# Edge sort by one-pass products in spans of 28 tiles, keys split as 256 by 196, and four neighbouring nodes per partition

### Which function is being tuned?

```python
h = relu(layernorm(x))
# layer 0: attention over edges, then a GRU cell
s = leaky_relu(bn(concat(h[src], h[dst]) @ W_align.T + b_align))
attn = exp(s - seg_max(s, src)[src]) / (segment_sum(e, src)[src] + 1e-8)
context = elu(segment_sum(attn * bn(h[dst] @ W_att.T + b_att), src))
x = x + gru(context @ W_ih.T, h @ W_hh.T, h)
# layer 1: two GIN convolutions
h = batchnorm(relu(layernorm(x)))
for W1, W2 in ((W1a, W1b), (W2a, W2b)):
    agg = segment_sum(h[src], dst, num_segments=50000)
    h = relu(batchnorm((h + agg) @ W1 + b1))
    h = relu(h @ W2 + b2)
x = x + h
```

### Which lines change?

Node rows are loaded and stored with four neighbouring nodes in each partition, where a partition held four nodes 128 apart. The transposes hT and yT are kept in DRAM group by group, as one contiguous row of 4 KB in each partition. The keys follow: the partition of a node is bits 2 to 8 of its number, its column the group times 4 plus the two low bits.

In the sort the column is halved: its lowest bit joins the row mask, now 256 wide as two halves of 128, and 196 columns are left. The table of places is held as a multiple (`coarse`, rounded by adding and subtracting 1.5 x 2^31) plus a remainder in PSUM, each small enough for products in the one-pass type; every 28 tiles (7 groups) the two are summed, rounded and seeded anew. The places and the score term lie side by side in one table of 392 columns, so four one-pass products give both. The products of a list go to two PSUM banks in turn. Only the edges by source are scattered in the sort; those by destination are scattered in the gate phase, two tiles a group, and read back in order after it. In the last group of the in phase the statistics are taken in four pieces, of 84 valid nodes each.

```diff
@@ -697,23 +697,21 @@
 
 def rows_dma(eng, dram, sbuf, g, dm, is_tail, sem, store=False):
 
-    def move(d, s, inc):
-        eng.dma_start(*((d, s) if store else (s, d))).then_inc(sem, inc)
-    if not is_tail:
-        move(dram[bass.ds(g * ROWS, ROWS), :].rearrange("(k p) c -> p k c", p=P), sbuf[:, :, :], 32)
-        return
-    n = len(dm.TAIL) - 1
-    assert n >= 1
-    move(dram[g * ROWS:g * ROWS + n * P, :].rearrange("(k p) c -> p k c", p=P), sbuf[:, 0:n, :], 16)
-    move(dram[g * ROWS + n * P:dm.N, :], sbuf[0:dm.TAIL[-1], n, :], 16)
+    n = dm.TP if is_tail else P
+    d = dram[bass.ds(g * ROWS, n * T), :].rearrange("(p k) c -> p (k c)", k=T)
+    t = sbuf[0:n, :, :].rearrange("p k c -> p (k c)")
+    eng.dma_start(*((d, t) if store else (t, d))).then_inc(sem, 32)
+
+
+def turned_dma(eng, dram, sbuf, g, sem, store=False):
+
+    d, t = dram[bass.ds(g * P, P), :], sbuf[:, :, :].rearrange("p c n -> p (c n)")
+    eng.dma_start(*((d, t) if store else (t, d))).then_inc(sem, 16)
 
 
 def parts_of(dm, is_tail):
 
-    n = len(dm.TAIL) - 1
...
-                    link(dve.tensor_scalar(part[0][:, :], raw[k][:, :], 7, None, ALU.arith_shift_right))
-                    link(dve.tensor_scalar(part[1][:, :], raw[k][:, :], P - 1, None, ALU.bitwise_and))
+                    link(dve.tensor_scalar(part[0][:, :], raw[k][:, :], 9, None, ALU.arith_shift_right))
+                    link(dve.tensor_scalar(part[1][:, :], raw[k][:, :], T - 1, None, ALU.bitwise_and))
                     link(dve.tensor_copy(edges.hi[:, :], part[0][:, :]))
                     link(dve.tensor_copy(edges.lo[:, :], part[1][:, :]))
+                    link(dve.scalar_tensor_tensor(out=edges.hi[:, :], in0=edges.hi[:, :], scalar=float(T), in1=edges.lo[:, :],
+                                                  op0=ALU.mult, op1=ALU.add))
+                    link(dve.tensor_scalar(part[0][:, :], raw[k][:, :], 2, None, ALU.arith_shift_right))
+                    link(dve.tensor_scalar(part[1][:, :], part[0][:, :], P - 1, None, ALU.bitwise_and))
+                    link(dve.tensor_copy(edges.lo[:, :], part[1][:, :]))
+                    link(dve.tensor_scalar(part[0][:, :], raw[k][:, :], 1, None, ALU.bitwise_and))
+                    link(dve.tensor_copy(edges.hi2[:, :], part[0][:, :]))
+                    link(dve.scalar_tensor_tensor(out=edges.lo2[:, :], in0=edges.hi2[:, :], scalar=float(P), in1=edges.lo[:, :],
+                                                  op0=ALU.mult, op1=ALU.add))
+                    link(dve.tensor_tensor(edges.hi2[:, :], edges.hi[:, :], edges.hi2[:, :], ALU.subtract))
+                    link(dve.tensor_scalar(edges.hi2[:, :], edges.hi2[:, :], 0.5, None, ALU.mult))
                     link(dve.tensor_copy(edges.pay[:, :, 0], key[k][:, :]))
                     other = key[1 - k]
...
-    AC = dm.AC
-    by_src = lists[0]
+    HI = dm.AC // 2
+    SPAN = 7
+    ROUND = 1.5 * 2.0 ** 31
+    by_src, by_dst = lists
     with ExitStack() as ctx:
         sp = Space(nc, ctx, "srt")
-        ohl = [[sp.sb(f"ohl{l}{s}", [P, T, P], BF16) for s in range(2)] for l in range(2)]
-        ohh = [[sp.sb(f"ohh{l}{s}", [P, T, AC], BF16) for s in range(2)] for l in range(2)]
-        ohlT = [[sp.sb(f"ohlT{l}{s}", [P, T, P], ONE_PASS) for s in range(2)] for l in range(2)]
+        ohl = [[sp.sb(f"ohl{l}{s}", [P, T, 2, P], BF16) for s in range(2)] for l in range(2)]
+        ohh = [[sp.sb(f"ohh{l}{s}", [P, T, HI], BF16) for s in range(2)] for l in range(2)]
+        ohlT = [[sp.sb(f"ohlT{l}{s}", [P, T, 2, P], ONE_PASS) for s in range(2)] for l in range(2)]
         keys = [[sp.sb(f"keys{l}{s}", [P, T]) for s in range(2)] for l in range(2)]
-        start_at, scanned, tmp, spare = ([sp.sb(f"{n}{l}", [P, AC]) for l in range(2)] for n in ("start_at", "scanned", "tmp", "spare"))
+        whole, shifted, start_at = ([sp.sb(f"{n}{l}", [P, 2, HI]) for l in range(2)] for n in ("whole", "shifted", "start_at"))
+        scanned, tmp, spare = ([sp.sb(f"{n}{l}", [P, dm.AC]) for l in range(2)] for n in ("scanned", "tmp", "spare"))
         base = [sp.sb(f"base{l}", [P, 1]) for l in range(2)]
-        term_up, term_low = ([sp.sb(f"term_{n}{l}", [P, AC], ONE_PASS) for l in range(2)] for n in ("up", "low"))
-        run = [[sp.sb(f"run{l}{k}", [P, AC]) for k in range(2)] for l in range(2)]
-        waste = [sp.sb(f"waste{l}", [P, 2 * AC + P]) for l in range(2)]
+        run = [[sp.sb(f"run{l}{k}", [P, 2, 2 * HI], ONE_PASS) for k in range(2)] for l in range(2)]
+        coarse = [[sp.sb(f"coarse{l}{e}", [P, 2, 2 * HI], ONE_PASS) for e in range(2)] for l in range(2)]
+        waste = [sp.sb(f"waste{l}", [P, 2 * HI + P]) for l in range(2)]
         before, inside, value = ([sp.sb(f"{n}{l}", [P, T]) for l in range(2)] for n in ("before", "inside", "value"))
-        place = [[sp.sb(f"place{l}{s}", [P, T], I32) for s in range(2)] for l in range(2)]
-        H = [sp.ps(f"hist{l}", [P, 512])[:, 0:AC] for l in range(2)]
-        look = [sp.ps(f"look{l}", [P, 512]) for l in range(2)]
-        found = [sp.ps(f"found{l}", [P, 512]) for l in range(2)]
+        place = [sp.sb(f"place{s}", [P, T], I32) for s in range(2)]
+        H = [sp.ps(f"hist{l}", [P, 2, HI]) for l in range(2)]
+        look = [[sp.ps(f"look{l}{k}", [P, 2, HI]) for k in range(2)] for l in range(2)]
         keyrow = sp.ps("keyrow", [P, 2, P])
...
+                def begin_span(e, slot):
+
+                    for l in range(2):
+                        dve.wait_ge(s_whole[l], e + 1)
+                        dve.tensor_scalar(shifted[l][:, :, :], whole[l][:, :, :], ROUND, None, ALU.add).then_inc(s_shifted[l], 1)
+                    for l in range(2):
+                        dve.wait_ge(s_shifted[l], e + 1)
+                        dve.tensor_scalar(coarse[l][slot][:, :, 0:HI], shifted[l][:, :, :], ROUND, None,
+                                          ALU.subtract).then_inc(s_coarse[l], 1)
+                    for l in range(2):
+                        dve.wait_ge(s_coarse[l], e + 1)
+                        dve.tensor_tensor(start_at[l][:, :, :], whole[l][:, :, :], coarse[l][slot][:, :, 0:HI].bitcast(F32),
+                                          ALU.subtract).then_inc(s_start[l], 1)
+
+                def end_span(n, slot):
+                    for l in range(2):
+                        dve.wait_ge(s_hist[l], n)
+                        dve.tensor_tensor(whole[l][:, :, :], H[l][:, :, :], coarse[l][slot][:, :, 0:HI].bitcast(F32),
+                                          ALU.add).then_inc(s_whole[l], 1)
+
+                begin_span(0, 0)
...
-                        dve.scalar_tensor_tensor(out=waste[l][:, P:P + AC], in0=look[l][:, 0:AC], scalar=1.0,
+                        dve.scalar_tensor_tensor(out=waste[l][:, P:P + HI], in0=look[l][k % 2][:, 0, :], scalar=1.0,
                                                  in1=ohh[l][s][:, k, :], op0=ALU.mult, op1=ALU.mult,
                                                  accum_out=before[l][:, k:k + 1]).then_inc(s_before[l], 1)
-                        dve.wait_ge(s_found[l], n + 1)
                         if not first_group(n):
                             dve.wait_ge(s_value[l], n)
-                        dve.scalar_tensor_tensor(out=waste[l][:, P + AC:], in0=found[l][:, 0:AC], scalar=1.0,
+                        dve.scalar_tensor_tensor(out=waste[l][:, P + HI:], in0=look[l][k % 2][:, 1, :], scalar=1.0,
                                                  in1=ohh[l][s][:, k, :], op0=ALU.mult, op1=ALU.mult,
                                                  accum_out=value[l][:, k:k + 1]).then_inc(s_value[l], 1)
...
+                def step(at):
+                    g, s, u = at.g, at.slot(2), at.use(2)
+                    more = not (at.last(dm.EG) or at.last(dm.EG - 1))
+                    for k in range(T):
+                        if k == T - 1 and last_of_span(at):
+                            end_span(T * g + T, span_slot(at))
+                            begin_span(span(at) + 1, 1 - span_slot(at))
...
-                            pe.matmul(H[l], ohl[l][s][:, k, :], ohh[l][s][:, k, :], start=False, stop=True,
-                                      skip_group_check=True).then_inc(s_hist[l], 1)
-                            if not first_group(n):
-                                pe.wait_ge(s_before[l], n)
-                            pe.matmul(look[l][:, 0:AC], ohlT[l][s][:, k, :].bitcast(F32), run[l][k % 2][:, :], start=True,
-                                      stop=True).then_inc(s_look[l], 1)
-                            if not first_group(n):
-                                pe.wait_ge(s_value[l], n)
-                            pe.matmul(found[l][:, 0:AC], ohlT[l][s][:, k, :], term_up[l][:, :], start=True, stop=False)
-                            pe.matmul(found[l][:, 0:AC], ohlT[l][s][:, k, :], term_low[l][:, :], start=False,
-                                      stop=True).then_inc(s_found[l], 1)
```

(128 more changed lines are left out.)

69 lines of the change are left out of this document (32 added, 37 removed).

### Where does the old version spend its time?

How to read it: one execution, slowest core, us unless ns; L and a number is a source line. 1 busy time by engine, 2 the same in 40 slices (tenths; PEclk the granted TensorE clock), 3 DMA queues, 4 the chain that set the end, 5 groups by cost and what they waited for, 6 DMA issues and landing times. The chain is left out here.

```text
span 5823.8 us, 98093 instructions
## 1 busy us (share of the span) xinstructions
PE 5291.3 (91%) x26028; PEld 4108.9 (71%) x26028; DVE 4338.7 (74%) x11755; ACT 2820.9 (48%) x4672; POOL 2120.2 (36%) x2211
## 2 busy tenths in 40 slices
PE   7998888849979999999999998969989988899798
PEld 6886666638868888888888886844449977455677
DVE  7788999958867777777777775448879943566566
ACT  5664333314435555555555554435547844455333
POOL 2222555536523333333333334744430066444000
PEclk8778999979989999999999998989999999899999
DMA  8994000016644444444444444979979988898899
GB/s 269 322 332 136 1 1 1 1 49 207 216 159 133 142 140 138 137 140 144 136 138 141 143 130 161 314 235 345 329 267 328 343 275 293 284 306 289 309 393 379
DMA packets 896954, 1194.95 MB, mean 205 GB/s; under 512 B 75902, under 2 KB 633140, under 8 KB 896870
## 3 DMA queue, kind: packets, MB, share of 16 engines
q1 hardware_dynamic: 493862, 647.40, 34.2%
q10 hardware_dynamic: 311232, 358.44, 17.4%
q0 software_dynamic: 91776, 188.20, 10.5%
HBM read 673.67 MB, written 565.88 MB: 213 GB/s over the span
## 5 line engine op out<-in xcount | busy, mean ns | idle before, releaser
L1898 POOL DMA_INDIRECT gi_a<-raw,all_dst_last x392 | 413.5, 1055 | 451.2 <-DVE gi_sum L2004 384.0
L1500 POOL TENSOR_TENSOR gru_rstd<-gru_rstd,all_minus_half 128x4 f32<-128x4 f32 x98 | 102.5, 1046 | 1157.5 <-DVE gru_shift L1721 1157.5
L1491 POOL DMA_INDIRECT gru_c<-context,all_src_last x392 | 472.5, 1205 | 116.4 <-issue 105.2
L1615 ACT ACTIVATE gru_new<-gru_pre,gru_bias 128x512 f32<-128x512 f32 x196 | 142.0, 725 | 755.8 <-DVE gru_pre L1685 755.8
L2085 ACT ACTIVATE go_aT<-go_yt,all_coef 128x512 f32<-128x512 f32 x392 | 296.5, 804 | 287.4 <-DMA go_yt<-yT 273.0
L647 DVE TENSOR_SCALAR sg_same<-sg_keyrow,sg_ids 128x128 f32<-128x128 f32 x784 | 211.6, 343 | 276.5 <-PE sg_keyrow L600 273.9
L615 PE MATMUL sg_total<-sg_msg,sg_same 128*128 128x256 f32 x1568 | 368.8, 389 | 50.3 <-DMA sg_msg<-z,all_dst_otherT 21.3
L2121 PE MATMUL go_prod<-all_w2b,go_aT 128*128 128x256 f32 x1568 | 364.6, 387 | 50.8 <-ACT go_aT L2085 50.8
L2121 PEld LDWEIGHTS go_prod<-all_w2b,go_aT 128*128 128x128 f32 x1568 | 291.9, 191 | 124.0 <-ACT go_aT L2085 71.3
L2149 DVE TENSOR_TENSOR go_lin<-go_prod,go_wide 128x512 f32<-128x512 f32 x392 | 261.4, 687 | 149.6 <-PE go_prod L2121 144.9
L664 ACT COPY sg_out<-sg_total 128x512 f32<-128x512 f32 x392 | 229.4, 585 | 294.6 <-PE sg_total L615 294.6
(11 more groups left out here) (368 smaller groups left out, 15687.0 us busy)
## 6 DMA issues: line engine op xcount, KB each, us to landing
raw<-sg_out SPq DMA_DIRECT2D x98, 1024.0 KB
yT<-gi_y ACTq DMA_DIRECT2D x194, 512.0 KB
go_yt<-yT SPq DMA_DIRECT2D x194, 512.0 KB
nrm_x<-in_x SPq DMA_DIRECT2D x97, 512.0 KB
h<-nrm_h ACTq DMA_DIRECT2D x97, 512.0 KB
hT<-nrm_hT SPq DMA_DIRECT2D x97, 512.0 KB
gru_hT<-hT SPq DMA_DIRECT2D x97, 512.0 KB
gru_x<-in_x SPq DMA_DIRECT2D x97, 512.0 KB
```

The source lines that it names most:

```text
L1491: pool.indirect_dma_start(c4[g % 4][:, k, :], None, ctx_dram, bass.IndirectOffsetOnAxis(ap=edges.last[:, n:n + 1], axis=0)).then_inc(s_c[g ...
L1898: pool.indirect_dma_start(a4[at.slot(4)][:, 2 * j:2 * j + 2, :].rearrange("p k c -> p (k c)"), None, raw, bass.IndirectOffsetOnAxis(ap=edg ...
```

### What were the times without the change?

| | |
|---|---|
| time, median of 3 runs | 5821.61 us (5819.2 to 5825.23) |
| the profiled execution: time | 5825.54 us |
| the profiled execution: span | 5823.8 us |
| TensorE matmuls busy | 5291.3 us (91%) |
| TensorE weight loads | 4108.9 us (71%) |
| VectorE busy | 4338.7 us (74%) |
| ScalarE busy | 2820.9 us (48%) |
| GpSimd busy | 2120.2 us (36%) |
| DMA packets | 896954, of 1194.95 MB, mean 205 GB/s |
| of these, under 2 KB | 633140 |

### What happened to the run time?

Change in run time: -2.2%.

The changed kernel takes 5,693.11 us (median of 4 runs, 5,684.93 to 5,697.81) against 5,820.4 us for the kernel before (4 runs): a ratio of 0.9781, with a 95% interval from 0.9767 to 0.9795. It is 127 us faster.

A forecast was written before the change was run, and what follows sets the result against it. VectorE was taken to hold the sort, with TensorE close behind. From 5,822 us, 70 in the sort and 40 in the layout were subtracted, giving 5,712; it predicted 5,710 us, 8 times in 10 between 5,610 and 5,780.

The forecast's parts named there:

- The main cause: Sort: VectorE, busy for 96%, holds it; its four masked sums a tile shrink from 392 to 196 columns.
- What one sum saves: Sort, VectorE: at 0.81 ns a column each masked sum loses about 160 ns, 0.64 us a tile, 125 us in all.
- The span ends: Sort: thirteen ends add eight wide VectorE operations each, about 4 us, 52 us in all.
- TensorE close to the end: Sort: TensorE at 2.7 us a tile, as close to the end as VectorE at 2.8.
- The scatters: Those by destination move into the gate stage, GpSimd 34% and TensorE 99.6% busy there, so they are hidden.
- The layout: Larger contiguous pieces quicken norm, last and first sum stages by 20, 10 and 10 us, until TensorE holds them.
- The way to a slower kernel: Sort: short products make TensorE the bound at 3.5 us a tile, span ends stall, rows bring nothing: 5,885 us; slower: 0.06.

### Why was the prediction right, and which terms were off?

The forecast was 5,710 us, between 5,610 and 5,780, from 70 us in the sort and 40 in the layout; 5,693 us was measured. That it came so near is partly luck: in the sort two terms were too pessimistic by 33 and 27 us, and waits of some 35 us were left out.

**The main cause was named rightly.** The prediction said that VectorE holds the old sort by its four masked sums a tile, and that halving their width is the gain. The sums went from 561 to 360 ns, and the sort from 687.5 to 581.5 us. With nothing undone but the width of the sums, all new products kept, the sort was back at 689.1 us and the kernel at 5,802 us. With the old sort put back in the new layout, taking one of the products of each list from TensorE gave nothing (5,801 us against 5,789 with it). The narrower masked sums are thus the main cause of the measured outcome: 106 of the 135 us between the two profiled executions are the sort's.

**What one sum saves was sized too small.** The prediction took a slope of 0.81 ns a column, between a sum of 128 columns over the key row (346 ns) and one of 392 over the looked-up bank, and so 160 ns a sum, 125 us in all. These two have other operands, and the slope between them is not that of one kind: the masked sum itself fell by 201 ns for 196 columns, 1.03 ns a column, 158 us in all. This term was 33 us too small, the largest error in the sort. The page "VectorE: DVE Perf Modes" of the Trainium skill (section on the TRN2 errata) gives (N + 151) / 0.96 ns for a float32 tensor_tensor, an estimate of 566 and 361 ns for 392 and 196 columns; this trace's masked sums, at 561 and 360 ns, agree within 1%, although they are another operation. For the 128 columns of the sum over the key row the same formula would give an estimate of 291 ns, and the trace has 347: it does not hold for that one.

**The span ends were miscounted.** The prediction counted thirteen at 4 us, 52 us. 196 tiles in spans of 28 make seven spans and six ends. Their price was right: with the ends left out the sort was 25 us shorter, 4 us for each. This step failed by 27 us. Together with the 33 us of the sums it is more than what the sort gave beyond the forecast, as the waits took some back.

**TensorE close to the end was right, and it took some of the gain back.** The prediction had 2.8 us a tile for VectorE and 2.7 for TensorE. In the changed kernel VectorE is busy for 526 / 196 = 2.7 us a tile and TensorE for 516 / 196 = 2.6, and a tile takes 2.97 us, 2.84 with the span ends left out: longer than either engine's work, as each waits for the other in turn. VectorE's waits for look-up products rose from 3.4 us to 38 in 540 us of the sort, and two one-pass products more a tile cost 55 us in the sort. With the measured terms the sum for the sort is 158 us from the sums, 10 from the one-hot masks (320 to 267 ns for one, 255 to 283 for the other, two of each a tile), less 25 for the span ends and 35 for the waits: 108 us, where 106 were measured. The terms are durations of single instructions, which overlap a little, and the 25 us of the span ends hold some of the waits, so that it closes to 2 us is no proof. The whole stretch says it more surely: VectorE's busy time fell by 135 us, from 661 to 526, and its idle time rose by 29. The prediction's own sum had 125 - 52 = 73 us, and left the waits out.

**The scatters are hidden in either place,** as predicted. With those by destination back in the sort the kernel took 5,693.6 us, and 5,693.1 without; the noise leaves room for some 10 us.

**The layout was right in sum and off in its parts.** Predicted were 20 us in the norm stage, 10 in the last and 10 in the first in phase, 40 in all; with the old sort in the new layout the whole gain was 37 us. The last stage gave 17: it was held by the DMA more than the prediction allowed, and moved 392 GB/s before and 417 after. The norm stage gave 13 us between the two traces. In the seven traces with the new layout it lasted from 461.7 to 467.2 us in six and 477.6 us in one, where the kernel before has 477.0; the longest was at a granted clock of 0.72 and the shortest at 0.75. One that had a clock of 0.73, as the kernel before had, took 466.2 us. So some 10 us seem to be the layout's and a few the clock's; that TensorE holds this stage is argued, not tested. The first in phase gave 2.5 us in one pair of traces and nothing in another (497.6 us before, 498.0 with the new layout and the old sort), with TensorE at 94 to 95% as before; the 10 us did not come. The gates gave 10 us that the prediction put at none, with the old sort as well as the new, so they come with the layout. In 1,700 us of them the waits of TensorE and its weight loads for a ScalarE result went from 16 to 5 us; why the layout ended them stays open. No run changed the rows of nodes without the transposes, so their shares are not known.

The page "DMA: Bandwidth & Descriptors" of the Trainium skill ("Where 436 GB/s comes from") puts the ceiling of the ports at 435 GB/s. The last stage agrees in staying under it: 392 before and 417 after. The same section says that between HBM and on-chip memory about 358 GB/s binds; both measured rates of this one-core run are above that, so it is not what held the stage.

**The way to a slower kernel,** TensorE as the bound of the sort at 3.5 us a tile, did not come: a tile took 2.97 us with the span ends in it.

### What carries over to other kernels?

Where one engine does short operations over a table in every step, one bit of the column index can be folded into the row: the sums get half as wide, and the price is paid in products, on an engine that must have room for it. Take the saving per column from two widths of the same operation; between unlike operations the slope misleads (0.81 ns against 1.03). Count how often a periodic cost occurs by dividing the tiles by the period before pricing it, and test which of two nearly level engines holds a loop by widening the one and adding to the other.

### What did the runs show that was not expected?

Less work on TensorE made this loop longer. With one of the found products of each list left out of the old sort, the kernel took 5,801 us against 5,789 (all four times of the one above all four of the other), TensorE's mean granted clock over the sort fell from 0.98 to 0.95, and the sort went from 687.4 to 697.3 us. Ahead of and between these falls TensorE had more pauses: it was busy for 82% of the sort instead of 88%. At a granted clock below 1.00 part of a window ran at 1.2 GHz and not 2.4. In windows of 20 us with a granted clock of 0.95 or less, 17 of 32 where it had been 6, VectorE was busy for 18.8 us on average, and for 19.3 in the others. The widened masked sums show the same fall, 0.95 over the sort against 0.99 in the changed kernel, with TensorE 81% busy instead of 88%. One pair of kernels carries the 12 us, and the 95% intervals of their ratios to the kernel before just overlap.

Rows of 4 KB in each partition instead of 1 and 2 KB took the last stage, where the DMA share is above 1, from 392 to 417 GB/s, 6% more. In the first in phase the same step lowered the DMA share from 0.99 to 0.94 and left the time as it was.
